# Moving the transposition of z by half a slot in a fused attention and expert kernel

**Profiler page.** The page is one execution under the profiler, slowest core; times in us unless marked ns, Lnnn a source line. Parts: engine busy times, 40 slices in busy tenths (PEclk is TensorE's granted clock), DMA queues, the critical chain, the costliest instruction groups (busy, mean ns, idle before and its releaser), DMA issues.

```text
span 1243.5 us, 24273 instructions
## 1 busy us (share of the span) xinstructions
PE 1019.8 (82%) x6746; PEld 474.5 (38%) x6747; DVE 867.7 (70%) x1586; ACT 787.0 (63%) x1296; POOL 676.2 (54%) x938
## 2 busy tenths in 40 slices
PE   4778989888888888889888888887777788888880
PEld 2212322322223233222223222231247677778780
DVE  7867878788787887978788787888422343345455
ACT  3367878787777777777687777776753333444440
POOL 6413264573856648475563847544367565555554
PEclk9679999999999999999999999999998788999995
DMA  8302021141212122121121212120122223244466
GB/s 248 84 27 69 15 69 49 52 111 39 83 44 61 48 64 76 33 77 48 52 58 54 78 31 77 39 64 14 55 64 73 69 60 88 77 147 137 142 206 217
DMA packets 98603, 96.32 MB, mean 77 GB/s; under 512 B 21862, under 2 KB 77779, under 8 KB 98515
## 3 DMA queue, kind: packets, MB, share of 16 engines
q1 hardware_dynamic: 89810, 77.34, 22.2%
q0 software_dynamic: 8704, 17.97, 4.3%
HBM read 40.91 MB, written 28.60 MB: 56 GB/s over the span
## 4 chain that ended last, share of the span: by engine, by line
PE 63%; ACT 16%; issue 7%; DVE 5%; another core or an unknown queue 5%; SPq 2%; DMA 1%; POOL 0%; DVEq 0%; ACTq 0%
PE ps L835 18%; ACT probs L1038 14%; PE ps L817 12%; PE ps L808 8%; PE ps L883 7%; PE ps L900 5%; PE ps L892 3%; DVE maxes L1267 2%; PE ps L746 2%; PE ps L742 1%; PE ps L739 1%; PE ps L737 1%; PE ps L767 1%; PE ps L876 1%
## 5 line engine op out<-in xcount | busy, mean ns | idle before, releaser
L1267 DVE TENSOR_REDUCE maxes<-ps 128x2 f32<-128x1024 f32 x512 | 615.4, 1222 | 150.4 <-PE ps L808 139.7
L1038 ACT ACTIVATE probs<-ps 128x1024 f32<-128x1024 f32 x512 | 523.5, 1022 | 178.1 <-PE ps L817 168.0
L817 PE MATMUL ps<-q_st,k_st 64*128 64x512 bf16 x1024 | 200.8, 388 | 104.0 <-ACT probs L1038 100.0
L835 PE MATMUL ps<-probs,v_aug 128*32 128x512 f32 x2048 | 276.2, 612 | 0.8 <-ACT o_aug L1034 0.8
L808 PE MATMUL ps<-k_st,q_st 62*128 62x512 bf16 x1024 | 205.2, 398 | 9.7 <-DVE maxes L1267 8.7
L1493 POOL TENSOR_TENSOR shift_h<-shift_n,one 16x128 bf16<-16x128 f32 x64 | 24.9, 389 | 274.1 <-ACT shift_n L1017 273.7
L1388 DVE COPY probs<-ps 88x256 f32<-88x256 f32 x144 | 60.5, 420 | 158.6 <-PE ps L892 82.4
L1539 POOL DMA_INDIRECT xs_d<-h,rows_o x128 | 125.2, 978 | 35.9 <-issue 35.9
L808 PEld LDWEIGHTS ps<-k_st,q_st 62*128 62x128 bf16 x1024 | 49.4, 93 | 236.8 <-issue 128.1
L817 PEld LDWEIGHTS ps<-q_st,k_st 64*128 64x128 bf16 x1024 | 50.8, 93 | 206.9 <-ACT probs L1038 158.5
L883 PE MATMUL ps<-wg_t,probs 128*128 x288 | 80.1, 362 | 43.1 <-ACT probs L1077 31.5
(11 more groups left out here) (218 smaller groups left out, 1326.3 us busy)
## 6 DMA issues: line engine op xcount, KB each, us to landing
q_st<-q_parts SPq DMA_DIRECT2D x96, 128.0 KB, 2.4
k_st<-k_parts SPq DMA_DIRECT2D x96, 128.0 KB
probs<-ys_d SPq DMA_DIRECT2D x24, 256.0 KB, 4.5
q_st<-xs_d SPq DMA_DIRECT2D x72, 65.0 KB
k_st<-xs_d SPq DMA_DIRECT2D x72, 65.0 KB
probs<-L_attn_x SPq DMA_DIRECT2D x4, 1024.0 KB, 8.4
x_r<-L_attn_x SPq DMA_DIRECT2D x16, 256.0 KB, 2.7
x_d<-x_s SPq DMA_DIRECT2D x16, 256.0 KB
```

The costliest lines, as they stand in the source:

```text
L817: mm = pe.matmul(ps[:, 2 * EXP_AREA + side, :], k_st[b % 2][rows, j, P * t:P * (t + 1)], q_st[b % 2][rows, j, :], start=True, stop=True)
L835: mm = pe.matmul(ps[VW * i:VW * (i + 1), PV_BANK, :], v_aug[bp % 2][:, hh, GROUP * gp + i, :], probs[:, gp % 2, i, S * hh:S * (hh + 1)], s ...
L1038: act.activation(probs[:, g % 2, pair_at:pair_at + 2, S * t:S * (t + 1)], ps[:, 2 * EXP_AREA:2 * EXP_AREA + 2, :], ACT.Exp, scale=SCALE).t ...
L1267: dve.tensor_reduce(maxes[g % 2][:, :, hh // 2, tile:tile + 1], ps[:, 2 * area:2 * area + 2, :], AX.X, ALU.max).then_inc(maxes_done, 1)
```

**Starting point.**

| What | Before |
|---|---|
| median of 3 runs | 1245.66 us |
| profiled execution, its own time / span | 1245.71 us / 1243.5 us |
| TensorE matmul busy | 1019.8 us (82%) |
| VectorE busy | 867.7 us (70%) |
| ScalarE busy | 787.0 us (63%) |
| GpSimd busy | 676.2 us (54%) |
| mean granted TensorE clock | 0.948 of full speed |

**Task.**

```python
h = _layernorm(x) * (1 + ca) + sa
q, k, v = h @ Wq.T + bq, h @ Wk.T + bk, h @ Wv.T + bv      # 16 heads of 8
attn = softmax(q @ k.T / sqrt(8))                          # 512 x 512 for each head
x = x + ga * ((attn @ v) @ Wo.T + bo)                      # z = ga * (...), x1 = x + z
h = _layernorm(x) * (1 + cb) + sb
x = x + gb * experts(h)                                    # 8 experts, the best 2 for each row
```

**Patch.** The step x1 leaves the first half of slot 10 and goes into the second half of slot 9, where it follows the value matmuls. The first half of slot 10 then has no step. VectorE handles a first-half step after the second row maximum of that slot, and a second-half step after the first row maximum of the next slot, so its sum (L1175) moves from behind the second maximum of slot 10 to behind the first. The four transpositions, the drain and their operands are the same.

```diff
     if not half:
         step = ("count", 0, 1) if (b, k) == COUNT_AT else ("o", s - 2, NS) if r == 1 else {
             2: ("where", b - 3, NB), 3: ("h2T", b - 2, NB), 4: ("v", b + 1, NB), 6: ("score", b - 2, NB),
-            7: ("oT", b - 1, NB), 8: ("y", b - 1, NB), 10: ("x1", b - 1, NB), 11: ("hT", b + 2, NB),
+            7: ("oT", b - 1, NB), 8: ("y", b - 1, NB), 11: ("hT", b + 2, NB),
             12: ("q", b + 2, NB), 14: ("k", b + 2, NB)}.get(k)
     else:
-        step = ("shift", s + 1, NS) if r == 0 else None
+        step = ("shift", s + 1, NS) if r == 0 else ("x1", b - 1, NB) if k == 9 else None
```

**After the run.** New time over old: 1.0056, so slower.

The changed kernel takes 1251.43 us (median of 15 runs, 1245.45 to 1255.61); the kernel before took 1243.7 us in the 15 runs beside it. The ratio is 1.0056, with a 95% interval of 1.0035 to 1.0077: about 7.0 us slower (0.0056 x 1243.7), with 4.4 to 9.6 us in the interval.

A forecast was written before the change was run, and what follows sets the result against it. In attention, gapless TensorE work (second half of slot 9) and the exponential's loop (first half of slot 10) were taken to alternate as limits; 1245.7 + 15 x 0.59 (8.9) = 1254.6, less a little: 1254.0 us, range 1249.5 to 1258.

The forecast's parts named there:

- work without slack counts in full: Second half of slot 9: TensorE has no gap there, so the transpositions push everything behind them 0.59 us later.
- slot 10 gives nothing back: First half of slot 10: the 1.50 us stay because the exponential must still be done; only the wait grows.
- VectorE's earlier sum: Next transposition's wait for VectorE's sum, 2.0 us in 10 places, lies under the exponential's loop; nothing credited.
- The prediction's rival: Later waits in the batch shrink by slot 9's 0.59 us: about 1243.5 us; chances within 0.5% 0.16, faster 0.04.
- The last of the 16 transpositions: Stands among the expert tiles, outside the attention stage; taken as neutral.
- the wait of slot 10: First half of slot 10: wait ahead of the next transposed scores grows from 0.21 to about 0.80 us.
- The sum's 15 x 0.59 = 8.9 us: Attention stage: 15 of the 16 transpositions each add 0.59 us in slot 9, 8.9 us together.
- The absolute time, 1254.0 us: Whole kernel: 1245.7 + 8.9 = 1254.6 us, less a little for batches where a later wait takes it up.

**Why the prediction was nearly right.**

**The main cause.** In the second half of slot 9 TensorE has no slack, and the four transpositions of z hold it for 0.59 us there. The distance between the transposed scores around them (the matmuls whose result ScalarE's exponential reads) went from 1.55 to 2.14 us in 14 batches and from 1.51 to 1.91 us in the last. In slot 10, where they stood before, they had filled time in which TensorE waits for ScalarE's exponential: the distance there is 1.50 us with them and without them. So 8.7 us are added over the 15 batches of the attention stage that have the step (23.1 to 31.8 us in the two traces), and nothing is taken off elsewhere in it that stands clear of the scatter; measured were 1251.43 against 1243.7 us, a ratio of 1.0056 (1.0035 to 1.0077), which is 7.0 us (4.4 to 9.6).

**The step that fixes it: work without slack counts in full.** The prediction held that the transpositions push everything behind slot 9. With TensorE's part of the change alone, VectorE's sum left in its old place, the kernel took 1.0061 (1.0025 to 1.0097) of the time before. With the transpositions done three times over in slot 9 it took 1.0169 (1.0115 to 1.0223), and by the rows 15 x (3.00 - 1.55) = 21.8 us, 1.0175; the same twelve transpositions in slot 10 took 1.0061 (1.0039 to 1.0083). Cut to one transposition, the slot 9 distance fell to 1.80 us, though the time of that run, 1.0049 (1.0012 to 1.0086), is too loose to show it.

**The step that makes it a loss and not a trade: slot 10 gives nothing back.** This held as well. With one transposition instead of four in the old place, the distance stayed 1.50 us and the time was 0.9979 (0.9949 to 1.0008) of the time before; only the wait became longer.

**VectorE's earlier sum.** The prediction gave no credit for the 2.0 us in which the next transposition, in slot 11, had waited for it (3.1 us with the waits of its weight loads). That held: with that part of the change alone the wait is gone and the ratio is 0.9993 (0.9960 to 1.0026). Slot 11 is also held by an exponential, for 1.50 us, and the wait only moved to the transposed scores.

**The way in which it would not have been slower.** The prediction's rival was that waits later in the batch shrink by what slot 9 gains. They didn't: the ten half-slots from the second half of slot 4 to the first half of slot 9, in which executions scatter, had 274.1 us and have 274.6 us over the 15 batches, and all half-slots outside these and the two of the change had 474.2 us and have 474.1 us.

**The last of the 16 transpositions**, which stands among the expert tiles, was taken as neutral. From the last transposed scores of the attention stage to the end it took 337.8 us before and 336.7 us after. That fits, but does not show it: the eight traces scatter there from 334.0 to 340.0 us.

**What missed.** The prediction read the wait of slot 10 from the idle column, as 0.21 us growing by 0.59 to about 0.80 us. It grew to 0.90 us: with the step, the scores behind it had started 0.90 us after the transposed scores before it, without it they start 0.22 us after them, which is 0.68 us earlier and not 0.59. And the slack had been 0.38 us and not 0.21, as the run with twelve transpositions in slot 10 showed: there the distance became 2.00 us, where 0.21 us of slack would give 2.17. The idle column counts from the modelled end of the matmul before, 0.39 us long, though the next matmul that has nothing to wait for starts 0.22 us after that one's start. This did not enter the sum, since a distance between starts had given the 1.50 us. The sum's 15 x 0.59 = 8.9 us should have been 8.7, as the last batch, without scores in that half, loses only 0.40 us. The absolute time, 1254.0 us, also came out 2.6 us too high; 2.0 us of that is the kernel before, 1245.66 us in the three runs at hand and 1243.7 us in fifteen.

**The page's totals would have misled.** TensorE's busy time fell, from 1019.8 to 1013.5 us, with the same 6746 matmuls, while the kernel became slower. The Trainium skill, "Perfetto Trace Analysis", section "Identifying the Most-Contended Engine", says that matmul busy time is not a good measure of how close TensorE is to its roofline, since pipelined instructions look smaller in a trace. That it is a poor measure the two traces bear out. These transpositions, however, look larger alone than what they cost in a row: four of them, 0.29 us long on the average, hold the engine for 0.59 us together.

**What to carry to other kernels.**

Where two engines hand one buffer back and forth, a small step of a third party is free in the half in which its engine waits for the other, up to the slack, and costs its full length in the half in which it doesn't; so ask of each place what the distance between the starts of the loop's own instructions would be without the step. Read that slack from distances between starts with and without a wait (0.60 - 0.22 = 0.38 us here), not from the idle column (0.21 us). To show that a small cost of 0.6% is what one believes, multiply it in both places: three times the transpositions made 1.7% in one and 0.6% in the other, while one in place of four made times (1.0049, 1.0012 to 1.0086, in slot 9) that could not be told from the full change. And add up distances by half-slot: in one execution with a single transposition in slot 9, 1259.35 us long, that showed 3.7 us at the step and 9.3 us in half-slots that the change does not touch.

**What the runs showed of the hardware.**

A row of 128x128 float32 transpositions costs 0.26 us for the first and 0.11 us for each further one from its own start until the next matmul starts (0.59 us for four, 1.47 us for twelve), although each is recorded as some 0.27 us long. The Trainium skill, "TensorE: Matmul & The Clock Gate", section "Part 4: PE-mode transpose", gives about 275 ns for one in a kernel's context, for bf16; the median duration here, in float32, is 273 ns, which agrees as the length of one but is over twice what each further one of a row costs.
